# A macaron block on one core: values and a copy moved to later slots, TensorE's expert loop written out, routing reordered

## The chip, the cores and the metric

One core of one Trainium2 chip runs the whole block in one launch. The metric is the device time of a launch in microseconds; the median of three runs is used. One further launch was taken with the hardware profiler, and all rows below are of that one.

## What is computed

```python
x = x + 0.5 * moe(layernorm(x))
x = x + attn(layernorm(x))
x = x + 0.5 * moe(layernorm(x))          # x: 8 x 512 tokens of 256 numbers, f32

def attn(x):                              # against 1024 fixed keys and values
    g = gelu(x @ keys.T)
    return g / norm(g) * sqrt(1024) @ values

def moe(x):                               # 8 experts, 2 for each token, capacity 1280
    logits = x @ Wg
    top_vals, top_idx = top_k(softmax(logits), 2)
    loc = running rank of the token within its expert, all first choices ahead of all second ones
    keep = loc < 1280
    gates = top_vals * keep, scaled to a sum of 1
    a, g = split(rows_of_expert @ W_in[e])     # 256 -> 2 x 512
    out = (gelu(a) * g) @ W_out[e]             # 512 -> 256
    return the gated sum of a token's two rows
```

## The kernel before

The 4,096 tokens lie in SBUF as 32 tiles of 128, four tiles a **chunk**, so eight chunks; chunks 8 to 15 in the code are the same tokens in the second expert layer. Five stages follow each other: routing, experts of layer 0, attention, the rest of routing of layer 1, experts of layer 1. Each engine has its own program, written out by hand in order, and semaphores join them. SyncE (SP) issues plain DMAs, GpSimd (POOL) the indirect ones.

**Routing of a chunk.** VectorE takes statistics of the tokens (`norm_first`, `norm_stats` and `norm_var`, lines 907 to 915), GpSimd raises the variance to the power -1/2 (`power_b`, 340 and 347), ScalarE applies it (`norm_b`, 763), TensorE transposes the tokens (`xn_transposes`, 540), ScalarE copies the two halves out (`xnT_copy`, 758), TensorE multiplies with the gate weights (`router_logits`, 548: 16 matmuls of 8 columns with 16 weight loads). Then VectorE's `route_choose` (917 to 941) takes the logits out (921), finds the two largest and their indices (924, 927), copies values and indices (929, 930), makes one-hots by comparing the copied indices with 0 to 7, one operation for each choice (936), and a running count over them (939). TensorE's `place` (556, 557) adds what lies on other partitions and in earlier tiles; VectorE's `route_place` (974 to 991) picks the rank out (978, 981), splits it into a row of 128 and a column by adding and then subtracting a large number (987, 988), and `mark` makes one-hots of row and column (952, 954, 957). ScalarE scales one (`code_partitions`, 797), and TensorE's `marks` (568) multiplies them, which puts each token's number at its slot. VectorE adds that to a table (`add_table`, 969 and 971). After the last chunk `route_rows` (993 to 1020) makes lists of row numbers from the table, and `gates` (1022 to 1035) the gates.

At the front these run over chunks 0 to 7: the first three chunks' statistics ahead, then for each chunk `route_choose`, `norm_first` of the chunk three later, `add_table` of the one before, `route_place`, and from chunk 4 on a part of the keys' subtraction (1147). There are two sets of statistics buffers, used in turn. TensorE's order for a chunk is `place`, transposes of the chunk two later with the logits of the next chunk between them, in chunk 2 the 16 transposes of the keys (659), then `marks`. GpSimd, after its constants, issues a copy of x in DRAM as four DMAs (490; the experts' sums are added to that copy), and then in its loop over chunks does `power_b`, in the first four chunks the two halves of the values (500, 501: rounded part and remainder, on which f32 products are built), in the last four the remainder of the first expert's weights (`split`, 363; ScalarE does the rounded part, 790). SP loads x, gate weights, keys (234) and values (236), and stores the normalised chunks (242).

**Experts.** A layer has eight experts with five slot blocks of 256 rows each. A pair of experts is 40 **steps**. In step s TensorE does the first product of step s + 2 (`front`, 602: 12 matmuls) and the second product of step s (`back`, 615: 6 matmuls); once in four steps it also transposes the next block's rows (584). Three pairs are a loop, the fourth is written out:

```python
                slot_transposes(0, 0)
                for s in range(LAG):
                    front(0, s)
                with pe.Fori(0, NPAIR - 1) as i:
                    for s in range(STEPS):
                        front(i, s + LAG)
                        back(i, s)
```

ScalarE takes the gelu (808), VectorE multiplies and splits (1069, 1071, 1073), splits the transposed rows (`slots_lo`, 1040) and the next expert's weights (`split_weights`, 1048). GpSimd copies a list of rows (373), gathers rows (385) and running sums (401), and stores the sums (410). SP's `load_weights` loads the four pieces of an expert's weights, each when that piece's remainder is made.

**Attention and what follows.** 64 steps, eight for each chunk: `scores` (691), gelu (864), `values` (702) three steps behind. The sum of squares of the gelu is made by ScalarE and GpSimd (517) and added up by `sum_squares` (711); VectorE's 1195 takes the mean, GpSimd the power, and VectorE adds the chunk's attention to x (1167), then takes its statistics; so routing of layer 1 begins two chunks behind and runs within these steps. The loops go three chunks past the last (`range(CH + 3)`, `range(CH + 2)`), and in these the last two chunks are routed, with the work at the same places of the eight steps; TensorE transposes through one bank (TP), `place` and `marks` write one other (RT), ScalarE makes the rounded part of the next weights in one go and GpSimd the four remainders (363).

## Time and profile before

| | |
|---|---|
| time, median of three runs (lowest to highest) | 1129.76 us (1128.05 to 1131.62) |
| the profiled execution: its time, its span | 1129.71 us, 1127.6 us |
| TensorE matmuls, busy | 1024.2 us, 91%, 7,922 instructions |
| TensorE weight loads (beside the matmuls), busy | 992.5 us, 88%, 7,922 instructions |
| VectorE, ScalarE, GpSimd busy | 783.8 us, 412.3 us, 669.8 us |

A span is from the first to the last instruction of the profiled execution. Busy shares are means over five stages with different limits, so they don't say what a change in one stage is worth. In rows of a timeline the first number is the start, the second the time that the row spans (of several instructions if "x4" stands behind), and in brackets stands how long the engine had been idle before and what released it. L548 is line 548 of the kernel.

### The profile page before, as it was taken

The page shows a single profiled execution, that of the slowest core. Times are in us where ns is not written, and L with a number is a line of the kernel's source. Part 1 is how long each engine was busy: PE and PEld are TensorE (multiplying, and loading weights), DVE is VectorE, ACT ScalarE, POOL GpSimd, SP SyncE. Part 2 cuts the span into 40 slices and gives each one's busy share as a digit, 9 for nine tenths or more (in the row PEclk, how much of TensorE's full clock was granted, in tenths as well). Part 3 has the DMA queues.
Part 4 walks back from the last instruction along what each step waited for, and adds up shares of the span by engine and source line. Part 5 has one row for each costly group of instructions (what it writes and reads, how often), then busy time and mean ns, then how long its engine had stood idle before and what let it go on. Part 6 is the DMA issues. An engine that isn't in the chain of part 4 may idle for free. (4 is left out here: it accounts for less than half of the span.)

```text
span 1127.6 us, 22685 instructions
## 1 busy us (share of the span) xinstructions
PE 1024.2 (91%) x7922; PEld 992.5 (88%) x7922; DVE 783.8 (70%) x2350; ACT 412.3 (37%) x826; POOL 669.8 (59%) x698
## 2 busy tenths in 40 slices
PE   3865999999999999679999999459999999999996
PEld 3765999999899999669998889449999999999996
DVE  3996777677677786545566665666777787777764
ACT  3632322222222222166777776322222322222221
POOL 4425677676676776435444444346777776777764
PEclk9956999999999999889999999659999999999998
DMA  9424334333343322150111111134343243432220
GB/s 361 142 78 97 112 113 117 99 106 115 102 113 102 109 70 82 62 193 20 38 39 38 39 38 39 56 96 92 114 123 102 77 126 112 130 92 75 64 66 22
DMA packets 73734, 106.24 MB, mean 94 GB/s; under 512 B 21918, under 2 KB 54690, under 8 KB 73584
## 3 DMA queue, kind: packets, MB, share of 16 engines
q0 software_dynamic: 23680, 56.62, 17.9%
q1 hardware_dynamic: 49968, 48.45, 13.8%
q8 instruction: 57, 0.93, 0.3%
q14 instruction: 29, 0.24, 0.1%
HBM read 81.98 MB, written 37.95 MB: 106 GB/s over the span
## 5 line engine op out<-in xcount | busy, mean ns | idle before, releaser
L602 PE MATMUL bank<-xT,w_hl 128*128 128x256 f32 x3840 | 522.7, 286 | 6.5 <-issue 3.7
L602 PEld LDWEIGHTS bank<-xT,w_hl 128*128 128x128 f32 x3840 | 486.2, 193 | 7.7 <-issue 4.1
L808 ACT ACTIVATE act<-bank 128x256 f32<-128x256 f32 x320 | 122.9, 384 | 534.5 <-PE bank L602 534.5
L615 PE MATMUL bank<-w_hl,m_ring 128*128 128x256 f32 x1920 | 283.4, 283 | 4.6 <-DVE m_ring L1073 2.6
L615 PEld LDWEIGHTS bank<-w_hl,m_ring 128*128 128x128 f32 x1920 | 253.2, 192 | 6.2 <-DVE m_ring L1073 3.6
L1069 DVE TENSOR_TENSOR act<-act,bank 128x256 f32<-128x256 f32 x320 | 133.8, 418 | 148.7 <-ACT act L808 148.1
L385 POOL DMA_INDIRECT slots<-normed_tokens,cur_in x160 | 162.1, 1013 | 72.0 <-issue 32.6
L1073 DVE TENSOR_TENSOR m_ring<-act,m_ring 128x256 fp32r<-128x256 f32 x320 | 137.1, 428 | 10.9
L517 POOL TENSOR_TENSOR sqsum<-sqsum,sq 128x512 f32<-128x512 f32 x56 | 72.5, 1296 | 110.2 <-ACT sq L877 110.0
L410 POOL DMA_INDIRECT token_sums<-slots,cur_out x80 | 86.0, 1075 | 46.7 <-issue 23.7
L1071 DVE CAST m_ring<-act 128x256 fp32r<-128x256 f32 x320 | 103.2, 322 | 11.0
L410 POOL DMA_INDIRECT out_x<-slots,cur_out x80 | 84.7, 1059 | 39.3 <-issue 21.2
L1185 DVE TENSOR_TENSOR w_hl<-act,w_hl 128x512 fp32r<-128x512 f32 x64 | 48.7, 761 | 83.5 <-ACT w_hl L868 83.5
L401 POOL DMA_INDIRECT slots<-out_x,cur_out x80 | 83.6, 1045 | 35.8 <-issue 24.1
L702 PEld LDWEIGHTS bank<-val,w_hl 128*128 128x128 f32 x768 | 100.3, 191 | 5.0
L401 POOL DMA_INDIRECT slots<-token_sums,cur_out x80 | 84.1, 1051 | 33.2 <-issue 25.0
L691 PE MATMUL bank<-w_hl,keyT 128*128 128x512 f32 x384 | 102.6, 404 | 0.7 <-ACT w_hl L852 0.7
L702 PE MATMUL bank<-val,w_hl 128*128 128x256 f32 x768 | 101.9, 283 | 0.0
L1088 DVE SCALAR_TENSOR_TENSOR slots<-bank,slot_gate,slots 128x256 f32<-128x256 f32 x160 | 69.5, 475 | 24.5 <-DMA slots<-out_x,cur_out 9.3
L691 PEld LDWEIGHTS bank<-w_hl,keyT 128*128 128x128 f32 x384 | 69.3, 192 | 13.0 <-ACT w_hl L852 1.1
L340 POOL TENSOR_TENSOR rstd<-var,neg_half 128x4 f32<-128x4 f32 x32 | 33.3, 1041 | 58.3 <-DVE var L915 51.5
L584 PE MATMUL bank<-ident,slots 128*128 128x128 f32 x320 | 49.8, 280 | 14.3 <-DMA slots<-normed_tokens,cur_in 7.6
(135 smaller groups left out, 990.5 us busy)
## 6 DMA issues: line engine op xcount, KB each, us to landing
normed_tokens<-xn SPq DMA_DIRECT2D x16, 516.0 KB, 3.7
w_raw<-in_L_ffn_W_in SPq DMA_DIRECT2D x32, 256.0 KB, 3.1
w_raw<-in_L_ffn_W_in SPq DMA_DIRECT2D x16, 384.0 KB, 3.1
w_raw<-in_L_ffn_W_out SPq DMA_DIRECT2D x16, 384.0 KB, 3.4
x<-in_L_attn_inputs SPq DMA_DIRECT2D x8, 512.0 KB, 7.6
out_x<-x SPq DMA_DIRECT2D x8, 512.0 KB, 2.9
x<-token_sums SPq DMA_DIRECT2D x7, 512.0 KB, 7.3
slots<-normed_tokens,cur_in POOLq DMA_INDIRECT x160, 3.5
```

Of the source, the lines that this page charges most:

```text
L385: nc.gpsimd.indirect_dma_start(out=slot_in[q % IN_BUFS][:, s, :], out_offset=None, in_=xnorm, in_offset=bass.IndirectOffsetOnAxis(ap=cur_i ...
L401: nc.gpsimd.indirect_dma_start(out=sum_rows[q % 2][:, s, :], out_offset=None, in_=sums[layer], in_offset=bass.IndirectOffsetOnAxis(ap=cur_ ...
L410: nc.gpsimd.indirect_dma_start(out=sums[layer], out_offset=bass.IndirectOffsetOnAxis(ap=cur_out[:, q // CPE, n:n + 1], axis=0), in_=sum_ro ...
L517: nc.gpsimd.tensor_tensor(sqsum[:, c % 2, :], sqsum[:, c % 2, :], sq[:, n % 2, :], ALU.add).then_inc(sq_added, 1)
L602: mm = nc.tensor.matmul(bank[s % 4][:, half * SW:(half + 1) * SW], w_in_hl[:, (q // CPE) % 2, a, kt, f0:f0 + P], xT[:, q % 2, c, kt, 0:SW] ...
L615: mm = nc.tensor.matmul(bank[4 + q % 2][:, sl * D:(sl + 1) * D], m_ring[:, s % 4, a, sl * P:(sl + 1) * P], w_out_hl[:, q // CPE, c, ft, :] ...
L691: mm = nc.tensor.matmul(bank[n % 2][:], keyT[:, a, kt, st * P:(st + 1) * P], aT[:, c % 2, b, kt, :], start=(m == 0 and kt == 0), stop=(m = ...
L702: mm = nc.tensor.matmul(bank[2 + 2 * (c % 2) + t // 2][:, (t % 2) * D:(t % 2 + 1) * D], ring[:, n % RING, a, t * P:(t + 1) * P], val[:, b, ...
L808: nc.scalar.activation(m_act[:, s % 4, :], bank[s % 4][:, 0:SW], ACT.Gelu).then_inc(gelu_done, 1)
L1069: nc.vector.tensor_tensor(h, h, bank[s % 4][:, SW:2 * SW], ALU.mult).then_inc(hid_done, 1)
L1071: nc.vector.tensor_copy(m_ring[:, s % 4, HI, :], h).then_inc(hid_hi, 1)
L1073: nc.vector.tensor_tensor(m_ring[:, s % 4, LO, :], h, m_ring[:, s % 4, HI, :].bitcast(F32), ALU.subtract).then_inc(hid_ready, 1)
```

## The change

- SP: values are loaded after the seventh store of a normalised chunk instead of before the first. In `experts` one wait for all four remainders stands ahead of the four pieces.
- GpSimd: the four copies of x go to chunks 2 to 5 of its loop, each behind a wait for the logits of the next chunk; the values leave its loop; of the first weights it makes two remainders of four, before each expert layer. The first eight gathers take their rows from the list itself.
- VectorE and ScalarE: the values are split under the last expert of layer 0. VectorE makes the other two weight remainders (`split_first`) between `route_rows` and `gates`. Six chunks' statistics are taken ahead, with a buffer for each chunk. One-hots are made from the indices as found, both choices in one operation; rounding is one operation with two steps. ScalarE normalises the next chunk ahead of a copy.
- TensorE: the loop over three pairs is written out. At the front the first half of the next chunk's logits goes ahead of `place`, and chunk 0's logits ahead of chunk 1's transposes.
- Behind attention the loops end at the last step, and the last two chunks' routing is written out in an order of its own, with more banks: TensorE does all values, the sum of squares, transposes, marks, logits; GpSimd makes one remainder ahead of the last power and one behind it.

```diff
@@ routing, SP and GpSimd
-            for h in range(2):
-                sp.dma_start(val_raw[h], val_v[:, h * (ST // 2):(h + 1) * (ST // 2), :]).then_inc(val_loaded, 16)
-
...
             for r in range(CH):
                 store_xn(r)
+                if r == 6:
+                    for h in range(2):
+                        sp.dma_start(val_raw[h], val_v[:, h * (ST // 2):(h + 1) * (ST // 2), :]).then_inc(val_loaded, 16)
...
             def experts(layer):
-                load_weights(1, PIECES * layer * E)
+                sp.wait_ge(w_split, PIECES * (layer * E + 1))
+                load_weights(1)
...
-            for n in range(4):
-                pool.dma_start(sums[0][n * part:(n + 1) * part, :].rearrange("(a r) d -> a (r d)", a=P),
-                               x_flat[n * part:(n + 1) * part, :].rearrange("(a r) d -> a (r d)", a=P)).then_inc(slot_stored[n % 2], 16)
             for c in range(CH):
                 if c + 3 < CH:
                     power_b(c + 3)
-                if c < 4:
-                    if c == 0:
-                        pool.wait_ge(val_loaded, 32)
-                    st = slice(c * (ST // 4), (c + 1) * (ST // 4))
-                    raw = val_raw[c // 2][:, c % 2 * (ST // 4):(c % 2 + 1) * (ST // 4), :]
-                    link(nc.gpsimd.tensor_copy(val[:, HI, st, :], raw))
-                    nc.gpsimd.tensor_tensor(val[:, LO, st, :], raw, val[:, HI, st, :].bitcast(F32), ALU.subtract).then_inc(val_ready, 1)
-                else:
-                    split(0, 0, c - 4)
-            pool.wait_ge(val_ready, 4)
+                if c in (2, 3, 4, 5):
+                    n = c - 2
+                    pool.wait_ge(logits_done, c + 1)
+                    pool.dma_start(sums[0][n * part:(n + 1) * part, :].rearrange("(a r) d -> a (r d)", a=P),
+                                   x_flat[n * part:(n + 1) * part, :].rearrange("(a r) d -> a (r d)", a=P)).then_inc(slot_stored[n % 2], 16)
+                if c >= 4:
+                    if c < 6:
+                        split(0, 0, c - 4)
             experts(0)
@@ experts, GpSimd
+                for q in range(4):
+                    load_first(q)
                 copy_rows(cur_in, rows_in, 0, 0)
-                pool.wait_ge(cur_ready, copies[0])
-                for q in range(4):
-                    load_slots(q)
@@ behind attention, GpSimd
+            split(0, E, 0)
+            power_norm(CH - 1)
+            split(0, E, 1)
+            power_b(2 * CH - 1)
             experts(1)
@@ TensorE
-                with pe.Fori(0, NPAIR - 1) as i:
+                for i in range(NPAIR - 1):
                     for s in range(STEPS):
                         front(i, s + LAG)
                         back(i, s)
...
-            router_logits(0)
+                if r == 0:
+                    router_logits(0)
             for c in range(CH):
+                if c + 1 < CH:
+                    pe.wait_ge(logits_read, c + 1)
+                    router_logits(c + 1, range(CT // 2))
                 if c >= 1:
                     pe.wait_ge(marks_ready, c)
                 place(c, bank[5])
...
                     if kt == 0 and c + 1 < CH:
-                        router_logits(c + 1)
+                        router_logits(c + 1, range(CT // 2, CT))
...
+            for n in range(ATT_STEPS - ALAG, ATT_STEPS):
+                values(n)
+            pe.wait_ge(att_added, CH - 1)
+            sum_squares(CH - 1)
+            xn_transposes(2 * CH - 2, 0, tp_free)
+            xn_transposes(2 * CH - 2, 1, (att_added, CH - 1))
+            pe.wait_ge(agelu_done, ATT_STEPS)
+            marks(2 * CH - 3, bank[0])
+            pe.wait_ge(msq_ready, CH)
+            router_logits(2 * CH - 2)
+            place(2 * CH - 2, bank[1])
+            xn_transposes(2 * CH - 1, 0, (xnT_ready, KT * (2 * CH - 2) + 1))
+            xn_transposes(2 * CH - 1, 1, (xnT_ready, KT * (2 * CH - 2) + 2))
+            router_logits(2 * CH - 1)
+            pe.wait_ge(table_added, 2 * CH - 2)
+            marks(2 * CH - 2, bank[0])
+            pe.wait_ge(marks_ready, 2 * CH - 1)
+            place(2 * CH - 1, bank[1])
+            totals(1, bank[3])
+            pe.wait_ge(table_added, 2 * CH - 1)
+            marks(2 * CH - 1, bank[0])
@@ ScalarE
+                    if ft == 0 and q % CPE and last and b == 1 and layer == 0:
+                        values_hi(q % CPE - 1)
...
+            for m in range(2):
+                act_e.wait_ge(w_loaded[m], 16 * PIECE_DMAS[m] * (E + 1))
+                weights_hi(0, m)
+            norm_b(2 * CH - 2)
+            code_partitions(2 * CH - 3)
+            for kt in range(KT):
+                xnT_copy(2 * CH - 2, kt)
+            for m in range(2, PIECES):
+                act_e.wait_ge(w_loaded[m], 16 * PIECE_DMAS[m] * (E + 1))
+                weights_hi(0, m)
+            norm_b(2 * CH - 1)
...
@@ VectorE
-                link(nc.vector.tensor_copy(choice[:, :, tiles], idx8[:, :, 0:K].rearrange("p t k -> p k t")))
...
-                for k in range(K):
-                    ins = nc.vector.tensor_tensor(onehot[:, k, :, 1:CT + 1], choice[:, k, tiles].unsqueeze(1).broadcast_to([P, E, CT]),
-                                                  iota_e[:].unsqueeze(2).broadcast_to([P, E, CT]), ALU.is_equal)
-                link(ins)
+                link(nc.vector.tensor_tensor(onehot[:, :, :, 1:CT + 1],
+                                             idx8[:, :, 0:K].rearrange("p t k -> p k t").unsqueeze(2).broadcast_to([P, K, E, CT]),
+                                             iota_e[:].unsqueeze(1).unsqueeze(3).broadcast_to([P, K, E, CT]), ALU.is_equal))
+                nc.vector.tensor_copy(choice[:, :, tiles], idx8[:, :, 0:K].rearrange("p t k -> p k t"))
...
-                link(nc.vector.tensor_scalar(rank_hi[:], rank_hi[:], ROUND, None, ALU.add))
-                link(nc.vector.tensor_scalar(rank_hi[:], rank_hi[:], ROUND, None, ALU.subtract))
+                link(nc.vector.tensor_scalar(rank_hi[:], rank_hi[:], ROUND, ROUND, ALU.add, ALU.subtract))
...
-            for c in range(3):
+            for c in range(EARLY):
                 norm_first(c)
             dve.wait_ge(pool_const, 1)
             for c in range(CH):
                 route_choose(c)
-                if c + 3 < CH:
-                    norm_first(c + 3)
+                if c + EARLY < CH:
+                    norm_first(c + EARLY)
...
             route_rows(0, RT, bank[4])
+            split_first(0)
             gates(0)
...
+            mean_square(CH - 1)
+            add_table(2 * CH - 3, bank[0])
+            attention_norm(CH - 1)
+            route_choose(2 * CH - 2)
+            route_place(2 * CH - 2, bank[1])
+            add_table(2 * CH - 2, bank[0])
+            route_choose(2 * CH - 1)
+            route_place(2 * CH - 1, bank[1])
+            route_rows(1, bank[3], bank[0])
+            split_first(1)
             gates(1)
```

## Rows read from the trace of the kernel before

**Rows 1.** Busy time by stretch: us, then each engine, granted clock, DMA share, GB/s

```profile
40.00:60.00 20.00, 16.63 (x100) 15.44 (x99) 19.07 (x93) 11.10 (x20) 6.11 (x8) 0.82 0.45 141
...
540.00:700.00 160.00, 159.00 (x1085) 144.61 (x1083) 100.85 (x363) 112.65 (x202) 69.44 (x65) 1.00 0.12 39
...
720.00:740.00 20.00, 7.26 (x38) 6.18 (x39) 12.48 (x47) 3.04 (x6) 5.10 (x3) 0.50 0.08 27
...
760.00:1127.00 367.00, 356.72 (x2979) 355.56 (x2977) 268.33 (x697) 98.67 (x223) 250.41 (x257) 0.99 0.33 92
```

**Rows 2.** Timeline of the first chunk's routing, 13 to 27 us

```profile
13.75 0.59 ACT L758 COPY xnT<-bank 128x512 f32<-128x512 f32 x1 [1.21 <-PE bank L540]
...
14.91 2.26 POOL L490 DMA_DIRECT2D token_sums<-in_L_attn_inputs  x4
...
22.59 0.19 DVE L921 COPY logits<-bank 128x32 f32<-128x32 f32 x1 [11.13 <-PE bank L548]
...
24.76 1.38 DVE L908 BATCH_NORM_STATS2 stats<-x 128x6 f32<-128x256 f32 x4
...
26.73 0.22 DVE L978 TENSOR_TENSOR picked<-bank,onehot 128x64 f32<-128x64 f32 x1
```

**Rows 3.** VectorE's lines by form, 22 to 88 us: busy us, mean ns, idle before

```profile
L988 DVE TENSOR_SCALAR rank_hi<-rank_hi 128x8 f32<-128x8 f32 x8 | 3.6, 452 | 0.3
L990 DVE SCALAR_TENSOR_TENSOR place_lo<-rank_hi,loc 128x8 bf16<-128x8 f32 x8 | 3.4, 430 | 0.0
...
L989 DVE TENSOR_TENSOR place_hi<-rank_hi,full 128x8 bf16<-128x8 f32 x8 | 1.4, 170 | 0.3
```

**Rows 4.** Timeline of chunks 1 to 3 of the front routing, 31 to 50 us

```profile
31.20 1.32 PE L568 MATMUL bank<-slots 128*128 128x160 bf16 x8 [0.95 <-ACT slots L797]
...
31.44 0.29 DVE L936 TENSOR_TENSOR onehot<-choice,iota_e 128x32 bf16<-128x32 f32 x2
...
32.34 0.23 PE L556 MATMUL bank<-onehot,before 128*128 128x64 bf16 x1
...
33.33 3.42 PE L548 MATMUL bank<-wg,xnT 128*128 128x8 f32 x16
...
44.23 1.29 POOL L501 TENSOR_TENSOR val<-sqsum,val 128x512 fp32r<-128x512 f32 x1
...
45.91 3.59 PE L659 MATMUL bank<-ident,w_raw 128*128 128x128 f32 x16
```

**Rows 5.** Timeline into the experts of layer 0, 90 to 113 us

```profile
91.70 1.33 POOL L385 DMA_INDIRECT slots<-normed_tokens,cur_in  x1 [0.87 <-POOL cur_in L373]
...
97.99 0.69 DVE L1040 TENSOR_TENSOR xT<-bank,xT 128x512 fp32r<-128x512 f32 x1 [1.99 <-ACT xT L803]
...
112.01 0.95 DVE L1048 TENSOR_TENSOR w_hl<-w_raw,w_hl 128x768 fp32r<-128x768 f32 x1
```

**Rows 6.** What TensorE waited for in the whole span: us, times, longest

```profile
PE bank L602 <- issue: 3.7, 2, 1.9
...
PE bank L615 <- issue: 2.0, 2, 1.2
```

**Rows 7.** DMA queues: packets, megabytes, share of 16 engines

```profile
q8 instruction: 57, 0.93, 0.3%
```

**Rows 8.** Timeline behind attention and into layer 1, 717 to 778 us

```profile
717.96 7.15 POOL L363 TENSOR_TENSOR w_hl<-w_raw,w_hl 128x768 fp32r<-128x768 f32 x4
...
718.04 2.08 ACT L763 ACTIVATE xn<-x,shift,rstd 128x256 f32<-128x256 f32 x4 [3.76 <-POOL shift L347]
...
730.51 3.55 PE L548 MATMUL bank<-wg,xnT 128*128 128x8 f32 x16 [0.77 <-ACT xnT L758]
...
734.10 0.19 DVE L921 COPY logits<-bank 128x32 f32<-128x32 f32 x1 [4.69 <-PE bank L548]
...
749.70 0.69 DVE L1040 TENSOR_TENSOR xT<-bank,xT 128x512 fp32r<-128x512 f32 x1 [0.94 <-ACT xT L803]
...
777.36 0.98 PE L615 MATMUL bank<-w_hl,m_ring 128*128 128x256 f32 x6 [1.32 <-DVE m_ring L1073]
```

More of the change, by code:

```diff
@@ L219, in lna_bank, with xnT_bank, sumsq_bank, kind_of @@
             return bank[4] if c == 0 and kt == 1 else TP
+        def xnT_bank(r, kt):
+            return bank[2] if r >= 2 * CH - 2 and kt == 1 else TP
+        def sumsq_bank(c):
+            return bank[3] if c == CH - 1 else RT
+        def kind_of(r):
+            return 1 + (r if r < CH else r % 2)
         def xn_slot(r):
@@ L379, in copy_mask, with load_first @@
                     nc.gpsimd.tensor_copy(cur_mask[:, b, :, :], choice_mask[:, cols, :]).then_inc(cur_ready, 1)
+                def load_first(q):
+                    for s in range(SL):
+                        n = q * SL + s
+                        nc.gpsimd.indirect_dma_start(
+                            out=slot_in[q][:, s, :], out_offset=None, in_=xnorm,
+                            in_offset=bass.IndirectOffsetOnAxis(ap=rows_in[:, n:n + 1], axis=0)).then_inc(slot_loaded[q], 16)
                 def load_slots(q):
@@ L509, in _ @@
             power_a(1)
-            for c in range(CH + 3):
+            for c in range(CH):
                 for st in range(ST):
                     n = c * ST + st
-                    if st >= 1 and n < ATT_STEPS:
+                    if st >= 1:
                         pool.wait_ge(sq_done, n + 1)
@@ L729, in _ @@
                         marks(CH + c - 3, RT)
-                    if st == 2 and 1 <= c <= CH:
+                    if st == 2 and c >= 1:
                         if c >= 3:
@@ L856, in _ @@
                 lna_hi(0, kt)
-            for c in range(CH + 3):
+            act_e.wait_ge(val_ready, 4)
+            for c in range(CH):
                 for st in range(ST):
@@ L1020, in route_rows, with split_first @@
                 link(nc.vector.tensor_tensor(loc[:, 1, :], loc[:, 1, :], gate_t[:, 1, :], ALU.add))
+            def split_first(layer):
+                for m in range(2, PIECES):
+                    cols = slice(m * WP, (m + 1) * WP)
+                    dve.wait_ge(w_hi, layer * E * PIECES + (m + 1))
+                    nc.vector.tensor_tensor(w_hl[:, 0, LO, cols], w_raw[:, cols], w_hl[:, 0, HI, cols].bitcast(F32),
+                                            ALU.subtract).then_inc(w_split, 1)
             def gates(layer):
@@ L1076, in front @@
                         slots_lo(i, q + 1)
+                    if ft == 0 and q % CPE and last and q >= CPE and layer == 0:
+                        values_lo(q % CPE - 1)
                     if ft == 0 and q % CPE and not (last and q >= CPE):
@@ L1177, in _, with mean_square, attention_norm @@
                 lna_lo(0, kt)
-            for c in range(CH + 2):
+            def mean_square(c):
+                dve.wait_ge(sumsq_done, c + 1)
+                nc.vector.tensor_scalar(var[:, ATT, :], sumsq_bank(c)[:, 128:128 + CT], 1.0 / S, None, ALU.mult).then_inc(msq_ready, 1)
+            def attention_norm(c):
+                dve.wait_ge(norm_ready, c + 1)
+                dve.wait_ge(av_done, ST * (c + 1))
+                for t in range(CT):
+                    ins = add_attention(c, t)
+                ins.then_inc(att_added, 1)
+                dve.wait_ge(att_added, c + 1)
+                for t in range(CT):
+                    ins = norm_stats(kind_of(CH + c), CT * c + t)
+                link(ins)
+                norm_var(kind_of(CH + c), varb_ready)
+            for c in range(CH):
                 stats_steps = {0: 0, 2: 1, 3: 2, 6: 3} if c else {2: 0, 3: 1, 4: 2, 6: 3}
```

126 lines of the change are left out of this document (59 added, 67 removed).

## The prediction

> **What bounds the kernel now.** I read the stretches first [rows 1]. In the experts (760 to 1127, and alike 100 to 472) TensorE is busy 357 of 367 us: its matmuls set the time there, and off-engine savings are worth nothing. In the routing before the first experts it is VectorE that is full (19.1 of 20 us at 40 to 60), and TensorE's 16.6 us there are mostly small matmuls. Between attention and the second experts nobody is full (12.5 of 20 us is the most): a chain of waits. So the change is worth what it takes from VectorE's row at the front, from the chain at the back, and from TensorE's own gaps in the experts. The attention between is TensorE's (159 of 160 us [rows 1]) and changes by nothing that I can see.
>
> **Front routing, on VectorE.** Five terms go down.
> (a) Choosing for chunk 0 begins at 22.59 after 11.13 us idle [rows 2]: TensorE did chunk 1's transposes before chunk 0's logits. Now the logits follow chunk 0's second copy (13.75 + 0.59 = 14.34) at once and take 3.5: the choice starts near 17.9. -4.7.
> (b) Six chunks' statistics instead of three are made ahead. One chunk's stand between 24.76 and 26.73 [rows 2], 1.97 us. The three of now end at 11.5 (22.59 less the idle 11.13); three more end at 17.4, still before 17.9, so they leave the loop for idle time. -5.9.
> (c) The values' split leaves GpSimd. The means of two VectorE lines of 8 columns are 452 and 430 ns, where their undisturbed neighbour takes 170 [rows 3]; their excess times 8 is 2.3 + 2.1 us. In time, the long ones stand beside GpSimd's two-input instructions, as the 1.29 us one at 44.23 [rows 4]. Sorted by which GpSimd work they met, and with three other lines' smaller cases, values cost 3.4 and the four weight splits 3.7 (an estimate, instruction by instruction). -3.4.
> (d) Two of four weight splits leave GpSimd's queue here; their share is 1.2. -1.2.
> (e) Eight chunks each lose one one-hot and one link (two one-hots take 0.29 [rows 4]; the new single one has 64 columns, bounded by 0.17 and 0.29, I take 0.21, near the row of its size) and one rounding step (0.20 from issue to issue). 0.19 + 0.20, times 8. -3.1.
> Down: 18.3 us. Up:
> (f) TensorE now computes half of the next chunk's logits ahead of `place`. For chunk 0 these need chunk 1's copies, near 21.5, and 1.7 for the half (3.42 for all [rows 4]): `place` lands at 23.5, VectorE is ready at 21.9. +1.7, and 0.2 before chunk 1.
> (g) From chunk 2 to 6 VectorE finishes a choice (22.59 to 24.76, less 0.2) and a table add (0.4) 2.4 us after its marks, but `place`'s product is there after marks (1.32), half logits (1.7) and its own 0.23 [rows 4]: 3.3. +0.9, five times, +4.5. Bounds: nothing if TensorE's small matmuls run at the upper of its two levels, twice that if the copies on ScalarE are late too. I take the rows' speed.
> (h) The 16 key transposes (3.59 [rows 4]) stand ahead of marks(2), which chunk 3's table add awaits; the shorter chunk no longer hides them. They leave TensorE faster for some us, so +1.8 of 3.6.
> Sum: -10.1, with 6 to 15 as ends.
>
> **What moves off.** Value loads go behind the seventh store on SyncE: ahead of the eighth store and the gates, needed 15 us later; stores 0 to 6 lose the loads ahead of them, on no path. The four copies of x (2.26 us of issues [rows 2]) leave idle time and now wait on the logits inside GpSimd's loop. Queued behind them are two rstd steps and the two weight splits, which have some 10 us of slack; the copies are due only at the first sums' load, past the start of the experts. On VectorE they cost between 0 and 2.3 if each blocks it; I take 0, since they fall into the chunks of (g), where it waits. The values' four copies and subtractions go under the last expert, where ScalarE and VectorE wait for TensorE half of the time; without that cover, 4 x (0.6 + 0.7) = 5.2 us.
>
> **Into the experts.** Weights' last two splits now stand on VectorE between rows and gates: 2 x 0.95 [rows 5] = 1.9. The first gather starts without the index copy, at least 0.87 sooner [rows 5], so it is no longer last: VectorE is. Its idle before the first slots was 1.99 in layer 0 [rows 5], so 0; in layer 1 it was 0.94 [rows 8], so +1.0 there. SyncE's wait for all four splits is over before the gates that precede it.
>
> **TensorE's loop.** Its idle put down to issue in the expert matmuls is 3.7 + 2.0 us, two times each [rows 6], all at 196 to 201 and 290 to 295, where the loop of layer 0 jumps back, in steps with no wait. Layer 1's two jumps show none, and straight code (the last pair, the attention) none. Written out: -5.7; from 0 to 5.7. The Trainium skill (Runtime: NRT & Kernel Launch, Instruction fetch mechanics) says that a taken branch to code outside the held pages stalls for a fetch. By it, all four jumps stall and the same price would give 11.4 and 1100 us; the trace shows that at two of four, so I keep 5.7.
>
> **Between attention and layer 1.** Now four weight splits (7.15 us on GpSimd from 717.96) press VectorE's choice for the next-to-last chunk, and TensorE's transposes and marks alternate in one bank, so that logits start at 730.51 and the last choice at 734.10 [rows 8]. In the new order two splits stand earlier. One pushes chunk 13's placing by some 2 us, so the last attention add comes only 1.4 sooner, and ScalarE's last normalising (718.04) starts at 716.6 and ends at 718.7. Two transposes in two banks, 1.1 + 0.9, and a copy: logits at 721.4 rather than 730.5, done at 725.0. But marks(14) now stand behind these logits and VectorE's table add ahead of the last choice waits for them: 1.3 + 0.7, the choice at 727.0. -7.1, with (e) -7.5. Less the 1.0 above: -6.5. Ends: 3 and 9.
> In layer 1 TensorE waited 1.32 at 777 for a gate product behind late sums [rows 8]; the gathers come 8 sooner, TensorE 6.5: -1.3, from 0.
>
> **Sum.** 10.1 + 5.7 + 6.5 + 1.3 = 23.6. The profiled execution took 1129.71 for a span of 1127.6, the median is 1129.76, so 0.05 apart: 1106.
>
> **Rivals.**
> 1. TensorE's order becomes the bound of front routing (0.20). For: `place` behind work that waits for ScalarE's copies, which wait for VectorE's marks. Against: each is issued well before its need. Another 1.4 on five chunks, 1113.
> 2. The written-out loop gives nothing (0.12): fetches are late elsewhere as much. For: layer 1 shows the gaps need not come from the jump. 1106 + 5.7 = 1112.
> 3. TensorE's small matmuls run faster through the front (0.15): denser work, as behind the key transposes. (g) and (h) vanish, 1100.
> 4. The back chain does not shorten (0.04): its splits press the marks of chunk 13 as they pressed chunk 14. 1112.5.
> 5. Slower (0.04): straight code is fetched late. The instruction queue moved 57 packets [rows 7]; if they are mostly TensorE's (7,922 matmuls and as many weight loads), that is 278 each, so a pair's 1,520 (40 steps of 18 and 40 transposes, twice) make 5.5, and six written-out pairs 33. At the 1.2 to 1.9 us that a gap takes at most [rows 6], 40 to 63 us in place of 5.7: 1152 to 1175. It decides from 15 such stalls on (18 us). Against: no straight stretch shows one. By the same section of the Trainium skill, crossing into the next block is mostly hidden.
>
> **How the numbers follow.** The forecast has 0.45; rivals as given. Forecast's own range, 1101 to 1111. With rivals 1 to 4 and two of them together, 1097 to 1116 leaves out some 2 in 10. Under 0.3% (3.4 us, the spread of the three runs) is about what a measurement tells; within it only rivals 1, 2 and 4 together (1125) come near: 0.02. Slower is rival 5: 0.04. Faster 0.94.
>
> **What would show it.** First choice near 18, VectorE's loop ending about 10 us sooner, no VectorE instruction of 8 columns over 1 us beside values; a wait of about 0.9 before the product behind `place` in chunks 2 to 6; no issue gap near 185 to 290; subtraction of weights between rows and gates; last choice to first expert matmul about 17; no 1.3 us wait in layer 1's second chunk. Gaps of 1 to 2 us by issue all through the experts, or a front loop as long as before, would make it wrong.

## The result and the profile after

The changed kernel takes 1102.2 us (median of 4 runs, 1101.9 to 1103.3) where the kernel before, run beside it, takes 1130.7: a ratio of 0.9751, interval 0.9734 to 0.9768, so 28 us faster. The profiled span went from 1127.6 to 1101.5 us.

The stretches of the changed kernel that answer to [rows 1] (us, then each engine's busy time, granted clock, DMA share, GB/s):

```profile
40.00:60.00 20.00, 16.66 (x106) 15.76 (x104) 16.10 (x74) 11.57 (x21) 5.32 (x6) 0.72 1.02 308
520.00:680.00 160.00, 159.75 (x1091) 145.28 (x1090) 94.13 (x336) 113.93 (x204) 69.14 (x64) 1.00 0.12 41
700.00:720.00 20.00, 8.32 (x43) 6.98 (x43) 11.78 (x55) 4.43 (x7) 2.51 (x3) 0.50 0.11 35
740.00:1100.00 360.00, 349.98 (x2923) 348.83 (x2921) 263.69 (x685) 96.19 (x218) 248.63 (x252) 1.00 0.33 94
```

VectorE is no longer full at the front (16.1 of 20 us, 19.1 before), and no other engine is. The DMA engines are, with a share of 1.02 (0.45 before), as the values and two of the copies of x now fall there, beside the first weights; no engine's wait between 40 and 60 us names a DMA. The experts are TensorE's as before. To see where 26.1 us of span went, I cut both profiled timelines at four instants: the first expert matmul of layer 0, the end of that layer, the attention's first transpose, the first expert matmul of layer 1. Each column is a difference of two start times (layer 0 and 1: to the end of the last expert matmul); what lies between them is 12.8 to 13.2 and 8.8 us in every kernel.

| us | front | layer 0 | attention to layer 1 | layer 1 | span |
|---|---|---|---|---|---|
| before | 98.74 | 372.48 | 266.42 | 368.40 | 1127.6 |
| after | 85.80 | 367.88 | 258.08 | 368.07 | 1101.5 |
| difference | -12.94 | -4.60 | -8.34 | -0.33 | -26.1 |

The front. The timeline of the changed kernel, from the first choice to the first additions of layer 0:

```profile
18.32 0.18 DVE L980 COPY logits<-bank 128x32 f32<-128x32 f32 x1
...
22.80 0.23 DVE L1036 TENSOR_TENSOR picked<-bank,onehot 128x64 f32<-128x64 f32 x1 [0.41 <-PE bank L578]
...
36.12 0.22 DVE L1036 TENSOR_TENSOR picked<-bank,onehot 128x64 f32<-128x64 f32 x1 [0.71 <-PE bank L578]
...
43.48 0.97 PE L568 MATMUL bank<-wg,xnT 128*128 128x8 f32 x8
...
43.70 0.49 DVE L1029 TENSOR_TENSOR table<-table,bank 128x320 f32<-128x320 f32 x1 [2.61 <-PE bank L589]
44.57 0.23 DVE L1036 TENSOR_TENSOR picked<-bank,onehot 128x64 f32<-128x64 f32 x1 [0.39 <-PE bank L578]
...
48.62 1.81 POOL L379 TENSOR_TENSOR w_hl<-w_raw,w_hl 128x768 fp32r<-128x768 f32 x1 [1.98 <-ACT w_hl L832]
48.69 1.77 DVE L988 COPY top<-top 128x8 f32<-128x8 f32 x1
...
65.43 0.22 DVE L1036 TENSOR_TENSOR picked<-bank,onehot 128x64 f32<-128x64 f32 x1 [0.30 <-PE bank L578]
...
83.22 0.59 ACT L850 CAST xT<-bank 128x512 fp32r<-128x512 f32 x1 [3.79 <-PE bank L605]
85.06 0.68 DVE L1105 TENSOR_TENSOR xT<-bank,xT 128x512 fp32r<-128x512 f32 x1
...
101.73 0.19 POOL L389 COPY cur_in<-rows_in 128x10 int32 x1 [1.47 <-DMA normed_tokens<-half_gate]
...
109.64 0.88 DVE L1155 SCALAR_TENSOR_TENSOR slots<-bank,slot_gate,slots 128x256 f32<-128x256 f32 x2 [3.83 <-DMA slots<-token_sums,cur_out]
...
111.69 0.98 PE L636 MATMUL bank<-w_hl,m_ring 128*128 128x256 f32 x6 [0.96 <-DVE m_ring L1138]
```

The first choice starts at 18.32 (22.59 in [rows 2]) with nothing idle ahead of it: the statistics fill the 11.13 us. The wait for the key transposes is there (2.61), the ones for `place` are small (0.41, 0.71, 0.39 and 0.30 in chunks 0, 2, 3 and 6, none in the others), and a GpSimd split still stretches a VectorE copy of 8 columns from 0.17 to 1.77. At the end of the stretch VectorE takes the first slots at 85.06, 1.25 after ScalarE had them (83.22 + 0.59): a new small wait. And the first additions (109.64) wait 3.83 us for sums that GpSimd asked for late, because it stood behind the gates' write (101.73); TensorE stops 0.96 us for that.

What TensorE waited for in the changed kernel (us, times, longest), which answers to [rows 6]:

```profile
PE bank L577 <- DVE prefix L997: 10.9, 5, 4.7
PE bank L589 <- DVE slots L1015: 9.3, 5, 3.0
...
PE bank L623 <- DVE xT L1105: 5.0, 2, 2.6
PE bank L636 <- DVE m_ring L1138: 4.8, 6, 1.6
```

No expert matmul waits for issue any more; 5.7 us did. Instead the second matmuls wait longer for VectorE, 4.8 us over both layers where it was 2.6.

The end of the attention, answering to [rows 8]:

```profile
692.72 1.66 DVE L1238 SCALAR_TENSOR_TENSOR x<-bank,rstd,x 128x256 f32<-128x256 f32 x4
...
697.90 2.08 ACT L805 ACTIVATE xn<-x,shift,rstd 128x256 f32<-128x256 f32 x4 [4.65 <-POOL shift L363]
...
702.72 3.58 PE L568 MATMUL bank<-wg,xnT 128*128 128x8 f32 x16 [0.72 <-ACT xnT L800]
...
707.51 0.49 DVE L1029 TENSOR_TENSOR table<-table,bank 128x320 f32<-128x320 f32 x1 [5.66 <-PE bank L589]
707.92 0.18 DVE L980 COPY logits<-bank 128x32 f32<-128x32 f32 x1
...
719.61 1.83 DVE L1084 TENSOR_TENSOR w_hl<-w_raw,w_hl 128x768 fp32r<-128x768 f32 x2
...
722.28 0.59 ACT L850 CAST xT<-bank 128x512 fp32r<-128x512 f32 x1 [3.77 <-PE bank L605]
723.88 0.68 DVE L1105 TENSOR_TENSOR xT<-bank,xT 128x512 fp32r<-128x512 f32 x1
```

Counted from the attention's start, the last choice comes at 241.4 (707.92 - 466.54) where it came at 250.1 (734.10 - 484.03). That is 8.7 us sooner; from there on it is 0.35 longer, and the stretch lost 8.3. Two things are still to be had here: the logits were done at 706.3, but VectorE waited for the marks (707.51), and the slots' split is 1.0 late behind the weights and the gates (723.88, ScalarE was done at 722.87).

### The profile page after: what moved, and what is told of

The parts are those of the page before. It is cut to its first block and busy times, and to the rows that moved or that the text cites. A ratio compares the mean times of both kernels' runs of the same rounds, so it can differ in the third digit from the quotient of the medians.

```text
span 1101.5 us, 22318 instructions
## 1 busy us (share of the span) xinstructions
PE 1020.6 (93%) x7922; PEld 990.6 (90%) x7922; DVE 771.9 (70%) x2326; ACT 413.8 (38%) x830; POOL 665.8 (60%) x686
## 5 line engine op out<-in xcount | busy, mean ns | idle before, releaser
L409 POOL DMA_INDIRECT slots<-normed_tokens,cur_in x144 | 146.7, 1019 | 66.2 <-issue 27.2
L425 POOL DMA_INDIRECT slots<-token_sums,cur_out x80 | 87.6, 1094 | 31.0 <-issue 24.2
L1272 DVE TENSOR_TENSOR w_hl<-act,w_hl 128x512 fp32r<-128x512 f32 x64 | 44.2, 691 | 88.3 <-ACT w_hl L918 88.2
L805 ACT ACTIVATE xn<-x,shift,rstd 128x256 f32<-128x256 f32 x94 | 48.7, 590 | 26.1 <-POOL shift L363 26.1
```

What stands on the lines that cost most here:

```text
L409: nc.gpsimd.indirect_dma_start(out=slot_in[q % IN_BUFS][:, s, :], out_offset=None, in_=xnorm, in_offset=bass.IndirectOffsetOnAxis(ap=cur_i ...
L425: nc.gpsimd.indirect_dma_start(out=sum_rows[q % 2][:, s, :], out_offset=None, in_=sums[layer], in_offset=bass.IndirectOffsetOnAxis(ap=cur_ ...
```

## The experiments

Theory: each part pays in its own stretch by what it takes from that stretch's bound, and the parts add up. Rivals: the front's gain is one part's alone and the others fall into waits; the loop written out only moves its gaps. Twelve kernels ran. Times are medians of 6 (e5: 12) runs, ratios are to the kernel before on the same chip.

| | time | ratio (interval) | front | layer 0 | attention to layer 1 | layer 1 |
|---|---|---|---|---|---|---|
| e1 loop back | 1115.7 | 0.9848 (0.9817-0.9879) | 86.37 | 378.86 | 258.91 | 368.78 |
| e2 three statistics ahead | 1111.0 | 0.9810 (0.9782-0.9838) | 91.25 | 368.79 | 257.94 | 369.48 |
| e3 values at the front | 1106.9 | 0.9778 (0.9747-0.9809) | 87.09 | 369.06 | 258.58 | 367.07 |
| e4 whole logits | 1109.3 | 0.9784 (0.9755-0.9813) | 87.50 | 371.28 | 258.56 | 369.06 |
| e5 before, loop written out | 1127.0 | 0.9939 (0.9917-0.9962) | 99.53 | 369.46 | 266.29 | 369.70 |
| e6 old end of attention | 1113.6 | 0.9831 (0.9800-0.9862) | 85.23 | 371.13 | 264.15 | 371.83 |
| e7 last choice first, splits on GpSimd | 1110.3 | 0.9812 (0.9782-0.9843) | 86.40 | 368.02 | 258.55 | 369.98 |
| e8 sums first | 1103.7 | 0.9741 (0.9711-0.9772) | 86.23 | 365.56 | 258.77 | 370.57 |
| e9 old one-hots and rounding | 1110.7 | 0.9808 (0.9774-0.9842) | 87.49 | 369.11 | 259.65 | 366.85 |
| e10 layer 0 splits on GpSimd | 1110.9 | 0.9797 (0.9763-0.9831) | 86.52 | 371.05 | 258.85 | 372.75 |
| e11 three edits | 1098.8 | 0.9703 (0.9667-0.9739) | 85.28 | 366.05 | 255.41 | 367.50 |
| e12 the changed kernel again | 1106.4 | 0.9770 (0.9737-0.9803) | 85.76 | 366.80 | 257.94 | 368.51 |

The changed kernel itself gave 1102.2 and, run again as e12, 1106.4, so a part of 1 to 3 us can't be read from times; the stretches are sharper. Kernels whose front is untouched (after, e1, e6, e7, e8, e12) have fronts of 85.23 to 86.40, mean 85.97; those whose attention is untouched (after, e1 to e4, e8, e10, e12) take 257.94 to 258.91 to layer 1, mean 258.45. Against these means I read the parts.

**e1, the loop.**

```
-                for i in range(NPAIR - 1):
+                with pe.Fori(0, NPAIR - 1) as i:
```

> The changed kernel with TensorE's expert loop as a loop of the device again; nothing else is undone. If the loop's turn was the cost (the first-layer stage became 4.60 us shorter and its issue gaps are gone), the first layer's stage from the first expert product to the last grows from 367.9 to 371 to 374 us, the second layer's by 0 to 1, and the time is 1102.2 + 3 to + 6. If the shorter first layer came from elsewhere (the copies of x and the splits out of the way), the stage stays at 367 to 369 and the time within 1 us of 1102.2. If straight code costs something that the device's loop saves, it falls below 1101.

Layer 0 took 378.86: more than either side expected. TensorE's waits in it (100 to 470 us), then three slices of it:

```profile
PE bank L636 <- issue: 3.9, 2, 2.3
PE bank L623 <- issue: 3.7, 2, 1.9
PE bank L636 <- DVE m_ring L1138: 2.1, 2, 1.7
```

```profile
186.00:192.00 6.00, 2.04 (x13) 1.86 (x14) 3.31 (x8) 0.38 (x1) 4.26 (x6) 0.76 0.31 92
192.00:198.00 6.00, 6.00 (x37) 6.00 (x37) 1.37 (x5) 0.38 (x1) 4.31 (x5) 0.67 0.32 90
114.00:120.00 6.00, 6.00 (x41) 6.00 (x39) 5.03 (x16) 1.32 (x3) 4.22 (x5) 0.72 0.49 155
```

The gaps are back, 7.6 us, at 186 to 192 and 283 to 288, again at layer 0's two jumps and at none of layer 1's (368.78, as without the loop). Around the first two of them, 1.80 and 2.33 us, the granted clock was 0.76 and 0.67 in two slices: 6 x (0.24 + 0.33) = 3.4 us of clock. The 2.33 us gap lies within the time at the lower level (0.50), and there nothing was lost; less half of it, about 2.3 remain. The third slice has 0.72 as well, 1.7 us, but behind the wait of 1.7 us for VectorE (at 112.94, the place where the changed kernel waits 0.96), which is not the loop's. So of the 11.0 us by which layer 0 is longer than in the changed kernel, about 9.9 are the loop's; with the 1.7 it makes 11.6, so the figures hold to within 0.6. The Trainium skill (Runtime: NRT & Kernel Launch, Instruction fetch mechanics) lets a taken branch to code outside the held pages stall for its fetch; the trace agrees for the jumps of layer 0 and not for those of layer 1, and no run here says why.

**e5, the loop written out in the kernel before, and nothing else.**

```
-                with pe.Fori(0, NPAIR - 1) as i:
+                for i in range(NPAIR - 1):
```

> The kernel before with nothing changed but TensorE's expert loop written out. By the prediction's term (issue gaps of 5.7 us in the trace of before) the first layer's stage goes from 372.5 to 366.5 to 368 us and the time falls by 4.5 to 5.7, a ratio of 0.995 to 0.996. By the rival that the loop gives nothing (the gaps only move to another wait) the stage stays within 1 us of 372.5. Putting the loop back into the changed kernel cost 11.0 us of that stage, 7.6 in issue gaps and the rest at a granted clock of 0.5: if that is the loop's true price, the stage here should fall by more than 6.

The ratio is 0.9939, some 7 us (4.3 to 9.4) by the interval, 4.9 by the medians; the profiled layer 0 fell by 3.0 only (372.48 to 369.46). No issue gap is left, but second matmuls now wait 2.2 us for VectorE's part in layer 0 (0.5 before), and TensorE's busy time there is 0.9 longer (367.2, 366.3). So the rival "nothing" is out, and the gain is the gaps less what waits next: 5.7 - 1.7 - 0.9 is about the 3.0.

**e2, the statistics.**

```
-EARLY = 6
+EARLY = 3
```

> The changed kernel with three norm statistics ahead of the first choice in place of six. If VectorE's time bounds the front (the prediction's term of 5.9 us), the first expert product moves from 85.8 to 91 to 92 and the time to about 1107.5 to 1108.5. If the statistics fall into VectorE's waits in the loop (0.41, 0.71, 2.61, 0.39, 0.30 us in the trace after, 4.4 in all), the loss is that much less, down to 1103.5. No change would mean that another engine sets the pace of the front.

The front is 91.25, +5.3: VectorE's first choice starts at 17.59 again, but after 5.04 us idle. The term stands nearly whole.

**e3, the values.**

```
             sp.dma_start(key_raw, key_v).then_inc(key_loaded, 16)
+            for h in range(2):
+                sp.dma_start(val_raw[h], val_v[:, h * (ST // 2):(h + 1) * (ST // 2), :]).then_inc(val_loaded, 16)
...
-                if r == 6:
-                    for h in range(2):
-                        sp.dma_start(val_raw[h], val_v[:, h * (ST // 2):(h + 1) * (ST // 2), :]).then_inc(val_loaded, 16)
...
+                if c < 4:
...
+                    link(nc.gpsimd.tensor_copy(val[:, HI, st, :], raw))
+                    nc.gpsimd.tensor_tensor(val[:, LO, st, :], raw, val[:, HI, st, :].bitcast(F32), ALU.subtract).then_inc(val_ready, 1)
...
-                        values_hi(q % CPE - 1)
...
-                        values_lo(q % CPE - 1)
```

> The changed kernel with the values loaded behind the keys and split by GpSimd in chunks 0 to 3 as before, while the two pieces of weights stay where the change has them. If VectorE is held up beside GpSimd's split (the prediction's term: four splits, 0.84 us each, 3.4 in all), the first expert product comes 2.5 to 4 us later and the time is 1104.7 to 1106.2. If the choices are bound by TensorE or the loads, 1102 to 1103. The load of the values in the front (1 MB) may make x late as well, which would give up to 2 us more.

The front is 87.09, +1.1, less than expected. In its timeline the wait for the table after the key transposes is shorter by as much as the values cost:

```profile
45.08 0.49 DVE L1032 TENSOR_TENSOR table<-table,bank 128x320 f32<-128x320 f32 x1 [1.28 <-PE bank L594]
```

It was 2.61: 1.3 us of VectorE's lost time falls into that wait.

**e4, the logits.**

```
-                if c + 1 < CH:
-                    pe.wait_ge(logits_read, c + 1)
-                    router_logits(c + 1, range(CT // 2))
...
-                        router_logits(c + 1, range(CT // 2, CT))
+                        router_logits(c + 1)
```

> The changed kernel with the logits of the next chunk in one piece behind the first transposes, as before; those of chunk 0 stay early. If splitting them in two costs (the prediction booked 1.7 for chunk 0 and 4.5 for chunks 2 to 6, but the trace after shows only 0.41, 0.71 and 0.30 of waits), the time falls by 0.5 to 1.5 us. If the half that stands ahead of the place matmuls brings the next choice forward, taking it away costs 1 to 6 us: VectorE then waits for logits at the head of each chunk. Within 0.5 us of 1102.2 if both sides cancel.

The front is 87.50, +1.5: the halves pay, though the prediction booked them as a cost. With whole logits VectorE waits at the head of the chunk, and later TensorE stops 2.50 us for late sums. Its timeline, then the slice behind that stop:

```profile
27.01 0.19 DVE L977 COPY logits<-bank 128x32 f32<-128x32 f32 x1 [2.76 <-PE bank L568]
...
41.03 0.19 DVE L977 COPY logits<-bank 128x32 f32<-128x32 f32 x1 [1.27 <-PE bank L568]
...
115.47 0.98 PE L636 MATMUL bank<-w_hl,m_ring 128*128 128x256 f32 x6 [2.50 <-DVE m_ring L1135]
```

```profile
114.00:120.00 6.00, 4.53 (x25) 4.53 (x26) 5.79 (x15) 0.38 (x1) 3.59 (x6) 0.72 0.44 140
```

A granted clock of 0.72 over 6 us is 1.7 us lost (6 x 0.28), on top of the 2.50: layer 0 is 3.4 longer than in the changed kernel, whose wait there is 0.96 with the clock at 1.00.

**e9, one-hots and rounding as before.**

```
+                link(nc.vector.tensor_copy(choice[:, :, tiles], idx8[:, :, 0:K].rearrange("p t k -> p k t")))
...
-                link(nc.vector.tensor_tensor(onehot[:, :, :, 1:CT + 1],
...
+                for k in range(K):
+                    ins = nc.vector.tensor_tensor(onehot[:, k, :, 1:CT + 1], choice[:, k, tiles].unsqueeze(1).broadcast_to([P, E, CT]),
...
-                link(nc.vector.tensor_scalar(rank_hi[:], rank_hi[:], ROUND, ROUND, ALU.add, ALU.subtract))
+                link(nc.vector.tensor_scalar(rank_hi[:], rank_hi[:], ROUND, None, ALU.add))
+                link(nc.vector.tensor_scalar(rank_hi[:], rank_hi[:], ROUND, None, ALU.subtract))
```

> The changed kernel with the one-hots made as before (from the choice cast to float, one operation for each of the two ranks) and the rounding in two steps. By the prediction's term (0.39 us a chunk) the first expert product comes 3.1 us later, at 88.9, the stretch from the attention to layer 1 grows by 0.8 (the last two chunks alone), and the time by 3.9. If VectorE's waits in chunks 1 to 6 take some of it up (0.71, 3.0 and 0.30 us of waits in the trace after), 1.5 to 2.5 at the front.

The front is +1.5, the end of the attention +1.2. In the rows of e9 a choice takes 2.33 us and a placing 3.09, against 2.16 and 2.89 in the changed kernel, so a chunk is 0.38 dearer, as expected; but only about half of 3.1 shows at the front, since waits get shorter (that for the table fell from 2.61 to 1.98).

**e10, the splits of layer 0.**

```
-                    if c < 6:
-                        split(0, 0, c - 4)
+                    split(0, 0, c - 4)
...
-            split_first(0)
```

> The changed kernel with the last two pieces of layer 0's first weights split by GpSimd in chunks 6 and 7 as before, not by VectorE behind the routing (layer 1 keeps VectorE's). If a small operation of VectorE loses 1.6 us beside each such split (1.77 and 1.84 for operations of 0.18 and 0.25 us in the trace after), the choices end 3.2 us later and the first product, which no longer waits for VectorE's 1.83, comes 1.9 to 2.1 us later, at 87.7 to 87.9. By the prediction's term of 1.2 with its cover, 85.8 to 87.

The front is +0.55, inside the spread: what VectorE gains by not splitting (1.83 us) it loses beside the splits, where the choices of chunks 6 and 7 are 2.1 longer. Not a part that pays at the front.

**e6, the end of the attention.** The loops run past the last chunk again on all four engines, with the waits, the banks and the order of before, and GpSimd makes all four splits again; the one-hots and the rest stay changed.

```
-            return bank[2] if r >= 2 * CH - 2 and kt == 1 else TP
+            return TP
...
-            for c in range(CH):
+            for c in range(CH + 3):
...
+                    if st == 1 and c == CH + 1:
+                        for m in range(PIECES):
+                            split(0, E, m)
...
-            mean_square(CH - 1)
-            add_table(2 * CH - 3, bank[0])
...
-            split_first(1)
```

> The changed kernel with the end of the attention (its last chunk's values, sums of squares, routing and the splits of the first weights of layer 1) in the order of before, on all four engines. If the written order at the end is the gain, the stretch from the attention's start to the first expert product of layer 1 grows from 258.1 to about 265 to 266.4 us and the time by 6.5 to 8.3. If the shorter one-hots, the rounding in one step and the statistics' own buffers carry part of it, the stretch grows by 4 to 6 only. Layer 1 itself stays at 368.

The stretch is 264.15, +5.7 (6.1 against the changed kernel's own profile): the second of the expected cases. With 1.2 from the one-hots (e9) that makes 6.9 of the 8.0 us between 266.42 and the mean of 258.45; about 1 us isn't taken apart. Layer 1 is 3.8 longer as well (371.83): TensorE stops 2.56 us at 761.04 for late sums, and the clock then falls to 0.75 for a slice.

**e7, a last choice sooner.**

```
             power_b(2 * CH - 1)
+            split(0, E, 2)
+            split(0, E, 3)
...
+            route_choose(2 * CH - 1)
             add_table(2 * CH - 2, bank[0])
-            route_choose(2 * CH - 1)
...
-            split_first(1)
```

> The changed kernel with two edits at the end of the attention: VectorE takes the last choice ahead of adding the marks of the chunk before (it waited 5.66 us for those marks, while the logits were there 1.6 us before the choice began), and the last two pieces of weights are split by GpSimd, which idles for 19 us there, in place of VectorE, which split them ahead of the gates and came 1.0 us late with the first slots. By the trace: 1.2 to 1.6 from the first and 1.0 from the second, so the first expert product of layer 1 comes 2.2 to 2.6 us earlier after the attention's start (258.1 to 255.5 to 256). The rival: GpSimd's splits hold VectorE up in the place step before (up to 1.85 us each), which leaves 0 to 1, or makes it slower by 1.

No gain (258.55): the rival. The timeline of e7:

```profile
698.54 3.57 POOL L379 TENSOR_TENSOR w_hl<-w_raw,w_hl 128x768 fp32r<-128x768 f32 x2
698.61 1.84 DVE L995 TENSOR_TENSOR onehot<-idx,iota_e 128x64 bf16<-128x64 uint32 x1
700.48 1.67 DVE L998 CAST choice<-idx 128x8 f32<-128x8 uint32 x1
...
710.14 0.19 DVE L982 COPY logits<-bank 128x32 f32<-128x32 f32 x1 [4.49 <-PE bank L570]
```

GpSimd's idle 19 us began when VectorE was in the middle of the choice for the next-to-last chunk. Two of VectorE's small instructions took 1.84 and 1.67 us (0.25 and 0.17 in the changed kernel), 3.1 us on the chain, and ate the 1.6 + 1.0 that the edit gained. The Trainium skill (SBUF — State Buffer, SBUF: two separate sides) calls the port pair of the two engines an exclusive lock; the row agrees, one small instruction per split.

**e8, the sums first.**

```
-                pool.wait_ge(gates_added, 16 * (layer + 1))
...
+                all_stored_before(0, 0)
+                pool.sem_inc(pool_step, 1)
+                for q in range(2):
+                    load_sums(0, q)
+                pool.wait_ge(gates_added, 16 * (layer + 1))
+                pair(0, False, True)
+                copies[0] -= 6
-                with pool.Fori(0, NPAIR - 1) as i:
+                with pool.Fori(1, NPAIR - 1) as i:
```

> The changed kernel with the loads of the first two chunks' sums issued by GpSimd ahead of its wait for the gates' write, and not behind that wait and the load of chunk 4's slots. The first addition (VectorE, 109.64 in the trace after, 3.83 of waiting for that load) then comes 2.5 to 4 us earlier, the wait of 0.96 us of TensorE at 111.69 goes, and with it the fall of the granted clock that the runs with a longer wait there show (1.73 to 2.50 us of wait, then a slice at 0.72). So the first layer's stage goes from 367.9 to 366.5 to 367. The rival: the load of chunk 4's slots, now behind, comes late for its transposes, and the stage gets longer by 1 to 3.

Layer 0 is 365.56, better than expected and shorter than in every other kernel here (the changed kernel's two profiles have 367.88 and 366.80). Layer 1 came out 2.5 longer (370.57), at a wait far behind the first sums. Its timeline there, and the slice:

```profile
919.79 1.10 PE L642 MATMUL bank<-w_hl,m_ring 128*128 128x256 f32 x6 [1.95 <-DVE m_ring L1144]
```

```profile
918.00:924.00 6.00, 4.21 (x22) 4.21 (x23) 4.37 (x12) 0.98 (x2) 4.43 (x5) 0.72 0.30 90
```

The changed kernel has a wait at the same place (1.65 at 920.02), with the clock at 1.00. By the time, e8 (0.9741) can't be told from the changed kernel (0.9751); the stage is what shows the gain.

**e11, the best of it**: e8's edit, e7's first edit without the splits, and the gates behind the split of the first slots.

```
-            gates(0)
...
                 slots_lo(0, 0)
+                gates(layer)
```

> The changed kernel with three edits: the sums of the first two chunks loaded ahead of the wait for the gates' write (2.3 us of the first layer's stage when done alone); the last choice ahead of the marks of the chunk before (1.6 of the end of the attention, as far as the earlier run could show it beside GpSimd's splits, which cost 3.2 there); and the gates computed behind the split of the first slots, which in both layers came 1.25 and 1.0 us late behind the split of the weights and the gates. Expected: first product of layer 0 at 84.6 to 84.8, the first layer's stage 365.6, the stretch to layer 1 255.3 to 255.8, and 1096 to 1098 in all. The rival: the gates, 0.7 to 2.6 us later, make the gates' rows late, and the first additions wait for them: no gain at the starts, 1099 to 1101.

Its timeline:

```profile
84.53 0.69 DVE L1111 TENSOR_TENSOR xT<-bank,xT 128x512 fp32r<-128x512 f32 x1 [1.55 <-ACT xT L856]
...
106.12 0.88 DVE L1161 SCALAR_TENSOR_TENSOR slots<-bank,slot_gate,slots 128x256 f32<-128x256 f32 x2
...
703.91 0.19 DVE L986 COPY logits<-bank 128x32 f32<-128x32 f32 x1 [4.49 <-PE bank L574]
...
718.84 0.69 DVE L1111 TENSOR_TENSOR xT<-bank,xT 128x512 fp32r<-128x512 f32 x1 [1.40 <-ACT xT L856]
...
914.39 0.99 PE L642 MATMUL bank<-w_hl,m_ring 128*128 128x256 f32 x6 [1.93 <-DVE m_ring L1144]
```

Every step is in it: the slots' split now waits for ScalarE in both layers, the first additions (106.12) wait for nothing, the last choice starts 239.7 after the attention's start (703.91 - 464.17; 241.4 in the changed kernel). The stretches are 366.05 and 255.41, about as expected; the first product, at 85.28, comes 0.5 later than expected, and the time is 0.8 above the expected range: 1098.8 against 1106.4 for the changed kernel on the same chip (e12), 7.7 us less; by the intervals, which touch at 0.974, it is faster but not by a margin that can be given closely.

**e12, the changed kernel once more.**

> The changed kernel as it is, beside the others of this call on the same chip: 1102 within 3 us. It is there to tell how far its own time moves with the granted clock: the runs with a wait of TensorE over 1.7 us in the expert stages showed a slice at 0.72 behind it, about 1.7 us each.

It took 1106.4 (1102.8 to 1109.0), 1.4 above the expected range. Once the first block is under way and the clock is up, its profiled layers show waits of 1.27 at most and no slice below 0.98, and that run took 1102.8. The longer runs weren't profiled, but each run's mean granted clock is on record: 0.956 in the shortest and 0.951 in the longest. By these, 0.005 x 1107, an estimate of 5.5 of the 6.2 us between them is clock; where it fell isn't in a trace.

## Why the prediction was right, and where not

- The front, -10.1 predicted, -12.9 measured. (a) and (b) stand: the first choice came 4.3 earlier (4.7), the statistics are worth 5.3 (5.9; e2). (c) and (e) were mis-sized, 3.4 and 3.1 against 1.1 and 1.5 (e3, e9), because a VectorE instruction saved only counts where VectorE doesn't wait for TensorE next: in VectorE's own rows the values cost 2.6 (0.8, 0.8 and 1.0 in three chunks of e3) and the old instructions 0.38 a chunk (e9). (d) can't be told from nothing (e10).
- The step that failed is (g), with (f): the product behind `place` was to cost 0.9 in each of chunks 2 to 6. The trace after shows 0.71, 0.39, 0, 0 and 0.30, 1.4 and not 4.5, and 0.41 (1.39 in e12) where (f) had 1.7 + 0.2. Chunk 2 is nearly as described. In chunk 3 the half logits took 0.97 us (43.48), not 1.7. In chunks 4 and 5 GpSimd's split held VectorE's choice for 1.77 and 1.84 us, so TensorE waited for the choice and not VectorE for the product. From chunk 5 on VectorE has the keys' subtraction (0.6 us) behind its marks, which the 2.4 of (g) left out. And the price was set against the old order, in which `place` cost VectorE no wait; e4 shows that the halves keep the next choice from waiting, 1.5 us of gain. (h), +1.8, was 2.6.
- Into the experts: "so 0 in layer 0" was wrong, 1.25 late there; 1.0 in layer 1 was right.
- The loop, -5.7: layer 0 lost 4.6 (5.7 in e12). The mechanism is shown by e1 and e5; the size isn't a constant, 3.0 (e5) to about 9.9 (e1) by the gaps themselves, what waits next and the clock.
- The end of the attention, -6.5 predicted, -8.3 measured, within its ends: ScalarE's last normalising started 231.4 after the attention's start (697.90 - 466.54), not 232.6, and the rest followed. The last attention add came 2.6 sooner by that count (692.72 - 466.54, before 712.85 - 484.03), where the prediction had 1.4; GpSimd's split held up the placing of chunk 13 by 1.5, not 2.
- Layer 1, -1.3: nothing came of it (-0.3; +0.1 in e12). The wait of 1.32 us at 777 is gone, others of 0.73 and 1.65 us stand at 827 and 920.
- The rivals: 1 and 4 didn't occur; 2 is refuted by e5 and e1; 3 in part: the small matmuls ran faster only in chunk 3, behind the key transposes; from 54 us on the clock is 0.50 as before, and the waits of chunks 4 to 6 were smaller by the splits and the keys' subtraction. 5 is refuted: no straight stretch shows an issue gap, though the queue of instructions moved 63 packets, 6 more than [rows 7].

The forecast, 1106.0, was 3.8 us above the 1102.2 measured; by spans the sum was -23.6 against -26.1. The misses partly hide each other: (f) and (g) were 4.6 too dear (6.4 against 1.8), (c) and (e) 3.9 too rich (6.5 against 2.6), the loop 1.1 and layer 1 1.0 too rich, the end 1.8 too poor. That they do is luck, and the single terms are less sure than the total. They don't add up to the 2.5 us of difference, as some are waits that stand in a trace and others are what taking one edit back costs. Taken back one at a time, the parts of the front cost 5.3, 1.1, 1.5, 1.5 and 0.5, 10.0 of its 12.8 us, so the gain isn't one part's alone; the earlier logits of chunk 0, the later copies of x and the first gathers were not taken back by themselves, so that all parts add up is not shown.

## What to carry to other kernels

Take a saving on a full engine at full price only as far as that engine doesn't wait right behind it; a wait in its loop, here for the key transposes, takes up the rest. When an idle engine gets work that holds a neighbour up, what counts is when the neighbour idles: 19 us of idle on GpSimd were worth nothing at their beginning. And look for the request that stands behind an unrelated wait in one queue, as the first sums stood behind the gates' write: moving it alone gave layer 0 its shortest time.

## What was not expected of the hardware

A short stop of TensorE inside full work can cost more than itself. Behind stops of 2.50 us (e4) and 1.95 us (e8) the granted clock of a 6 us slice was 0.72, 1.7 us more, and so it was behind 1.73 us in e1 (at 112.94). Behind 0.96 and 1.65 us (after) it stayed at 1.00. Length alone doesn't say it: behind a stop of 1.93 us in e11, at the place of that in e8, the clock stayed up. The stretch around it, columns as above:

```profile
912.00:918.00 6.00, 4.07 (x34) 3.87 (x34) 4.63 (x13) 1.83 (x4) 4.24 (x6) 1.00 0.31 91
```

Nor did it fall behind gaps of 1.94 us in e1 (at 285) and of 1.9 us in [rows 6]; what sets these apart from the 1.73 and 1.95 us is open. The times of one kernel that differ by several us from run to run would fit such falls, and the mean clocks of e12's runs do, but only one run of each kernel was profiled, so that is an argument and not shown.
